# Two decoder layers on one core: another order and lead of each engine's calls in four attention stages

## The diff under test

In each of the four stages the loops of PE, DVE, ACT and POOL get another order of calls and other leads; the calls themselves stay. All loops now begin at tile 0 in step 0, so steps of different engines with the same s need not run at the same time. In the lists below n+k is the lead of a call: in one pass of the loop it works on tile s+k.

In matrix memory the parameters, which one queue loaded ahead of the first context tile, now come on two queues, the first context tile ahead of them, and PE, DVE and ACT wait for them only after their first calls. The diff of its PE loop and loads, and the one wait that changes in memory retrieval:

```diff
--- mlstm, PE
-                pe.wait_ge(loads, 144)
-                pe.wait_ge(ones_by_pool, 1)
-                pe.wait_ge(folded_by_dve, 1)
-                for s in range(-LEAD, TILES):
-                    if 0 <= s + 1 < TILES:
-                        score(s + 1)
-                    if 0 <= s < TILES:
-                        attend(s)
-                    if 0 <= s + LEAD < TILES:
-                        turn(s + LEAD)
-                        gates(s + LEAD)
-                        center(s + LEAD)
-                    if (s + 2) % 4 == 0 and 0 <= (s + 2) // 4 < GROUPS:
-                        turn_floor((s + 2) // 4)
+                for s in range(TILES + 9):
                     if 0 <= s < TILES:
+                        turn(s)
+                    if s == 0:
+                        pe.wait_ge(loads, 144)
+                        pe.wait_ge(ones_by_pool, 1)
+                        pe.wait_ge(folded_by_dve, 1)
+                    if 0 <= s - 9 < TILES:
+                        attend(s - 9)
+                    if (s - 7) % 4 == 0 and 0 <= s - 7 < TILES:
+                        turn_floor((s - 7) // 4)
+                    if 0 <= s - 7 < TILES:
+                        score(s - 7)
+                    if 0 <= s - 1 < TILES:
+                        gates(s - 1)
+                    if 0 <= s - 6 < TILES:
+                        center(s - 6)
--- mlstm, ACT
+                nc.scalar.dma_start(PM[:, :], io["pair_mask"]).then_inc(loads, 16)
+                nc.scalar.dma_start(BIF[:, :], io["b_if"]).then_inc(loads, 16)
+                nc.scalar.dma_start(CENTER[:, :], io["center"]).then_inc(loads, 16)
+                nc.scalar.dma_start(RST[:, :], io["resets"]).then_inc(loads, 16)
+                nc.scalar.dma_start(SELP[:, :, :], io["select_pos"]).then_inc(loads, 16)
--- mlstm, SP
+                context_in(0)
+                nc.sync.dma_start(WIF[:, :, :], io["w_if"]).then_inc(loads, 16)
+                for n in range(1, ROWS):
+                    context_in(n)
+                nc.sync.dma_start(SELN[:, :, :], io["select_neg"]).then_inc(loads, 16)
+                nc.sync.dma_start(NMT[:, :], io["neg_causal_key"]).then_inc(loads, 16)
+                nc.sync.dma_start(LNB[:, :], io["ln_scale"].to_broadcast([128, 256])).then_inc(loads, 16)
+                for n in range(ROWS, TILES):
+                    context_in(n)
--- infini, DVE, raw_norms
-                    if n >= 2:
-                        dve.wait_ge(relevance_by_pe, n - 1)
+                    if n >= 1:
+                        dve.wait_ge(relevance_by_pe, n)
```

More of the change, by code:

```diff
@@ L1931, in center @@
                 def center(n):
+                    pe.wait_ge(turned_by_act, n + 1)
                     if n >= 1:
@@ L2067, in finish @@
                     nc.vector.tensor_tensor(rows(n), rows(n), T1[b][:, :, :].rearrange("p h d -> p (h d)"), ALU.add).then_inc(residual_by_dve, 1)
[L2069 to L2073, removed]
-                    if 0 <= s - 1 < TILES:
[L2075 to L2085, removed]
+                for s in range(TILES + 13):
+                    if s == 2:
+                        dve.wait_ge(loads, 144)
+                        nc.vector.tensor_tensor(WIF[:, 2:4, :], WIF[:, 2:4, :], WIF[:, 4:6, :], ALU.add).then_inc(folded_by_dve, 1)
+                    if 0 <= s < TILES:
+                        statistics(s)
+                    if (s - 9) % 4 == 0 and 0 <= s - 9 < TILES:
+                        gates((s - 9) // 4)
+                    if 0 <= s - 10 < TILES:
+                        mask(s - 10)
+                    if 0 <= s - 1 < TILES:
+                        normalize(s - 1)
+                    if 0 <= s - 12 < TILES:
+                        widths(s - 12)
+                    if 0 <= s - 10 < TILES:
+                        product(s - 10)
+                    if 0 <= s - 13 < TILES:
+                        finish(s - 13)
             @block.scalar
@@ L2093, in turned @@
                     nc.scalar.activation(XC[n % KEPT][:, :, :].rearrange("p c t -> p (c t)"), PS[6][:, :], ACT.Copy).then_inc(turned_by_act, 1)
+                    if n == 0:
+                        act.wait_ge(loads, 144)
+                        act.wait_ge(ones_by_pool, 1)
                     for par in range(2):
@@ L2143, in lift @@
                     nc.scalar.activation(HQ[b][:, :, :], H[b][:, :, 0:16], ACT.Square).then_inc(squared_by_act, 1)
[L2145 to L2151, removed]
-                    if 0 <= s < TILES:
[L2153 to L2159, removed]
+                nc.scalar.dma_start(PM[:, :], io["pair_mask"]).then_inc(loads, 16)
[3 more added lines that the diff above has]
+                nc.scalar.dma_start(SELP[:, :, :], io["select_pos"]).then_inc(loads, 16)
+                for s in range(TILES + 8):
+                    if 0 <= s < TILES:
+                        turned(s)
+                    if 0 <= s - 7 < TILES:
+                        exponent(s - 7)
+                    if 0 <= s - 1 < TILES:
+                        gates_up(s - 1)
+                    if (s - 4) % 4 == 0 and 0 <= s - 4 < TILES:
+                        log_forget((s - 4) // 4)
+                    if (s - 6) % 4 == 0 and 0 <= s - 6 < TILES:
+                        floors((s - 6) // 4)
+                    if 0 <= s - 6 < TILES:
+                        values_up(s - 6)
+                    if 0 <= s - 8 < TILES:
+                        lift(s - 8)
             @block.gpsimd
@@ L2181, in head_power, with context_in @@
                     nc.gpsimd.tensor_tensor(rs[b][:, :], wide[b][:, :], NEGHALF[:, :], ALU.pow).then_inc(rs_by_pool, 1)
[L2183 to L2187, removed]
+                for s in range(TILES + 12):
+                    if 0 <= s < TILES:
+                        row_power(s)
+                    if 0 <= s - 12 < TILES:
+                        head_power(s - 12)
             @block.sync
             def _(sp):
[L2191 to L2200, removed]
+                def context_in(n):
                     if n >= ROWS:
@@ L2416, in route @@
                     last.then_inc(routed_by_pe, 1)
-                for s in range(-2, TILES + 2):
-                    if 0 <= s + 1 < TILES:
-                        rotate(s + 1)
+                for s in range(TILES + 5):
                     if 0 <= s < TILES:
[L2422 to L2427, removed]
+                        turn_rows(s)
+                    if s == 0:
                         pe.wait_ge(loads, 128)
                         pe.wait_ge(folded_by_dve, 1)
-                    if 0 <= s + 1 < TILES:
-                        score(s + 1)
-                    if 0 <= s < TILES:
-                        attend(s)
-                    if 0 <= s - 1 < TILES:
[L2435 to L2443, removed]
+                    if 0 <= s - 5 < TILES:
+                        route(s - 5)
+                    if 0 <= s - 1 < TILES:
+                        score(s - 1)
+                    if 0 <= s - 3 < TILES:
+                        turn_context(s - 3)
+                    if 0 <= s < TILES:
+                        project(s)
+                    if 0 <= s - 2 < TILES:
+                        attend(s - 2)
+                    if 0 <= s - 3 < TILES:
+                        out_project(s - 3)
+                    if 0 <= s < TILES:
+                        value(s)
+                    if 0 <= s < TILES:
+                        rotate(s)
+                    if 0 <= s - 4 < TILES:
+                        turn_hidden(s - 4)
+                    if 0 <= s - 1 < TILES:
+                        turn_weights(s - 1)
             @block.vector
@@ L2534, in _ @@
[L2534 to L2538, removed]
-                    if 0 <= s - 3 < TILES:
[L2540 to L2544, removed]
-                    if 0 <= s < TILES:
[L2546 to L2554, removed]
+                for s in range(TILES + 7):
+                    if s == 1:
+                        dve.wait_ge(weighed, 64)
+                        for W in (WQ, WK):
+                            for c in range(2):
+                                last = nc.vector.tensor_scalar(W[:, c, :], W[:, c, :], LNW[:, c:c + 1], None, ALU.mult)
+                        last.then_inc(folded_by_dve, 1)
+                        for c in range(2):
+                            last = nc.vector.tensor_scalar(WV[:, c, :], WV[:, c, :], LNW[:, c:c + 1], None, ALU.mult)
+                        last.then_inc(folded_by_dve, 1)
+                        dve.wait_ge(loads, 128)
+                    if 0 <= s < TILES:
+                        statistics(s)
+                    if 0 <= s - 6 < TILES:
+                        mean_square(s - 6)
+                    if 0 <= s - 7 < TILES:
+                        logits(s - 7)
+                    if 0 <= s - 3 < TILES:
+                        soften(s - 3)
+                    if 0 <= s - 2 < TILES:
+                        products(s - 2)
+                    if 0 <= s - 5 < TILES:
```

(108 more changed lines are left out.)

193 lines of the change are left out of this document (89 added, 104 removed).

## The program it belongs to

```python
# matrix memory, 16 heads of 16, sequences of 64; q is the normed row, k = v = ctx
log_f_cum = cumsum(log_sigmoid(x @ Wf + bf)); log_D = log_fg + (x @ Wi + bi)     # x = [q, k, v]
D = exp(log_D - max(log_D)); C = (qh @ kh.T / sqrt(dh)) * D
normalizer = maximum(abs(C.sum(-1)), exp(-max_log_D))
h = (C / (normalizer + EPS)) @ vh; out = layernorm_per_head(h) * ln_scale

# first softmax attention (head of the first mixture of experts)
h = rms(x, w_ln1); q, k = rope(h @ wq + bq, h @ wk + bk); v = h @ wv + bv
x = x + softmax(q @ k.T * HEAD_DIM ** -0.5, causal) @ v @ wo; logits = rms(x, w_ln2) @ w_router

# attention with memory retrieval
sigma_q = elu(q) + 1; raw = sigma_q @ memory_norms; w = softmax(raw.mean(-1) over memories)
mem_out = sum(w * (sigma_q @ memories) / clip(raw)); out = (g * mem_out + (1 - g) * local_out) @ w_o.T

# cross attention
scores = Q @ K.T + slope * rel, masked; out = softmax(scores) @ V @ Wo       # K, V from ctx
```

## The kernel as it stood

| | |
|---|---|
| time, median of 3 runs | 6353.45 us (6350.19 to 6357.06) |
| profiled execution, its own time | 6398.69 us |
| its span in the trace | 6396.9 us |
| PE busy | 5836.3 us (91%) |
| DVE busy | 4333.3 us (68%) |
| ACT busy | 3753.7 us (59%) |
| mean granted TensorE clock | 0.964 |
| tiles of matrix memory: last products with the values | 4097.9 to 4395.0 us |
| first softmax attention: first transposes to last router products | 4410.5 to 4797.4 us |
| memory retrieval: first projections to last weight transposes | 5248.9 to 5655.5 us |
| cross attention: first weight transposes to last router products | 5691.6 to 6019.0 us |

### Its profile

How to read it: one execution, slowest core, us unless ns; L and a number is a source line. 1 busy time by engine, 2 the same in 40 slices (tenths; PEclk the granted TensorE clock), 3 DMA queues, 4 the chain that set the end, 5 groups by cost and what they waited for, 6 DMA issues and landing times. The chain is left out here.

```text
span 6396.9 us, 126892 instructions
## 1 busy us (share of the span) xinstructions
PE 5836.3 (91%) x45072; PEld 4550.3 (71%) x45072; DVE 4333.3 (68%) x8987; ACT 3753.7 (59%) x8473; POOL 1931.1 (30%) x2390
## 2 busy tenths in 40 slices
PE   8999999999999999999999999786889989988879
PEld 5777777777777777777777777675665666667546
DVE  5777777777777777777777777566762237766513
ACT  5677766767766776766777666453651434444313
POOL 2333333333333333333333333232113310001233
PEclk9999999999999999999999999887999999999989
DMA  6200000000000000000000000000002255010124
GB/s 209 65 2 6 5 2 6 4 3 6 1 6 7 1 6 6 2 6 6 2 6 5 2 6 1 28 15 28 2 2 78 91 162 172 2 32 15 60 72 154
DMA packets 164245, 205.77 MB, mean 32 GB/s; under 512 B 22891, under 2 KB 149612, under 8 KB 162928
## 3 DMA queue, kind: packets, MB, share of 16 engines
q1 hardware_dynamic: 148592, 159.99, 8.1%
q0 software_dynamic: 12960, 34.63, 1.5%
q10 hardware_dynamic: 2016, 2.37, 0.1%
HBM read 158.14 MB, written 114.16 MB: 43 GB/s over the span
## 5 line engine op out<-in xcount | busy, mean ns | idle before, releaser
L1713 POOL TENSOR_TENSOR gsa_amb<-gsa_aab,gsa_yb 128x256 f32<-128x256 f32 x64 | 59.9, 937 | 867.7 <-ACT gsa_aab L1565 867.7
L1735 POOL TENSOR_TENSOR gsa_ama<-gsa_aaa,gsa_ya 128x256 f32<-128x256 f32 x64 | 62.4, 975 | 803.0 <-ACT gsa_aaa L1634 803.0
L1548 ACT ACTIVATE gsa_gwva<-PSA,gsa_wcv 128x1024 f32<-128x1024 f32 x64 | 71.2, 1113 | 374.9 <-PE PSA L967 374.9
L1624 ACT ACTIVATE gsa_gwvb<-PSA,gsa_wcv 128x1024 f32<-128x1024 f32 x64 | 71.2, 1113 | 295.8 <-PE PSA L1123 295.8
L955 PE MATMUL PSA<-XT,gsa_wa 128*128 128x512 f32 x256 | 150.0, 716 | 46.7 <-issue 38.5
L1719 POOL TENSOR_TENSOR gsa_ssa<-gsa_ssa,gsa_neghalf 128x4 f32<-128x4 f32 x64 | 64.7, 1011 | 304.3 <-DVE gsa_ssa L1350 304.3
L455 ACT ACTIVATE ffn0b_sl<-PSA 128x512 f32<-128x512 f32 x48 | 28.7, 597 | 207.0 <-PE PSA L162 207.0
L1740 POOL TENSOR_TENSOR gsa_ssb<-gsa_ssb,gsa_neghalf 128x4 f32<-128x4 f32 x64 | 64.4, 1007 | 269.2 <-DVE gsa_ssb L1475 269.2
L263 DVE TENSOR_TENSOR ffn0b_hidden<-ffn0b_sl,PSA 128x512 f32<-128x512 f32 x48 | 33.0, 687 | 163.8 <-ACT ffn0b_sl L455 163.8
L2181 POOL TENSOR_TENSOR mlstm_rs<-mlstm_wide,mlstm_neghalf 128x16 f32<-128x16 f32 x32 | 95.3, 2980 | 140.9 <-DVE mlstm_wide L2058 140.9
L1928 PE MATMUL PSA<-mlstm_XC,mlstm_WIF 128*128 128x128 f32 x512 | 95.5, 363 | 45.7 <-ACT mlstm_XC L2093 45.7
(11 more groups left out here) (758 smaller groups left out, 20366.6 us busy)
## 6 DMA issues: line engine op xcount, KB each, us to landing
pairs<-in_blank SPq DMA_DIRECT2D x2, 35904.0 KB, 126.4
ffn0b_XS<-pairs SPq DMA_DIRECT2D x71, 132.0 KB
ffn1b_XS<-pairs SPq DMA_DIRECT2D x71, 132.0 KB
gsa_wa<-in_w_heads SPq DMA_DIRECT2D x16, 512.0 KB, 3.6
X<-in_x SPq DMA_DIRECT2D x8, 512.0 KB, 6.8
mlstm_CX<-in_ctx SPq DMA_DIRECT2D x32, 128.0 KB, 2.1
ffn0b_WGU<-results SPq DMA_DIRECT2D x8, 512.0 KB, 5.3
ffn0b_WD<-results SPq DMA_DIRECT2D x8, 512.0 KB, 6.0
```

## Measured

Faster: a run takes 3.9% less time than it did.

| | before | after |
|---|---|---|
| median | 6355.26 us | 6106.94 us |
| ratio, with its 95% interval | | 0.9609 (0.9592 to 0.9627) |
| profiled execution, its own time | 6398.69 us | 6103.39 us |
| its span | 6396.9 us | 6101.6 us |
| PE busy | 5836.3 us | 5740.8 us |

The change saves 248 us, twice the forecast, and lies outside the range. The profiled execution of before is 43 us above its median: behind the cross attention it took 377.9 us, and 330.1 to 333.0 us in each of the other traces of this study, so only the four stages are compared from here on, not the spans.

A forecast was written before the change was run, and what follows sets the result against it. TensorE was taken to set the pace in all four stages. From 6353 us, 110 us of refilled idle time and 15 us of returned clock were subtracted, giving 6228 us, 8 times in 10 between 6180 and 6292 us.

The forecast's parts named there:

- I take back 75% of the 146 us: 110 us.: All four stages: TensorE stood idle 32.4, 47.5, 30.1 and 35.8 us in steady stretches, together 146; 110 us would come back.
- about 15 us of the 167.60 busy: Matrix memory: granted clock 0.82, others 0.96 to 1.00; fewer gaps return part of it, about 15 us of TensorE's busy time.
- these waits can be filled: TensorE's waits for gate products (29.0 us), router product (19.6), output projection (35.0) and weight transposes (12.0) can be filled, not vanish.
- the weight transposes that the prediction named: Memory retrieval: transposes of the weights account for another 12.0 us of TensorE's waiting, for half of the tiles.
- leaves little slack: First softmax stage: VectorE at 222 of a 253 us floor leaves little slack, as TensorE calls still wait on VectorE chains.
- a loop over it as the way to a slower kernel: Cross-engine loop longer than a tile's TensorE work; half a microsecond per tile gives about 6415 us; chance of slower 0.06.
- about cancel: Shorter fills at the head of matrix memory and two or more extra drain steps per stage about cancel.

## Afterwards

### Why the prediction was wrong

The direction was right, the size was half: 6228 us forecast, 6180 to 6292 as the range, 6106.94 measured.

**The main cause.** In the old orders the engines held each other up: on TensorE and VectorE calls stood in the same step right behind, or behind something slower than, the call that freed their operand or their accumulator bank. The new orders change that on several engines together, and TensorE's idle time over the four stages falls from 257 to 105 us, its busy time by 91 us. In the two softmax stages no part of the change that was tried does it alone: with TensorE's new order only, the first softmax attention took 551 us for 387 and the cross attention 463 for 348; with ScalarE's new order added, 347 and 352; with one VectorE call moved as well, 328 and 325; with everything 312 and 288. In the cross attention none of the gain came before VectorE's order changed too. In retrieval VectorE's new order alone gave 13 us, TensorE's and VectorE's together all 49. Not tried: VectorE's order alone in the softmax stages, and TensorE's alone in retrieval.

**Failed: "I take back 75% of the 146 us: 110 us."** The 146 us were TensorE's idle time in one steady stretch of each stage. By their matmul counts these stretches hold 104 of the 128 tiles; taken to all tiles the idle time was 183 us, an estimate, and 257 us with the heads and tails of the stages. 152 us came back, by the same estimate 149 of them in the steady tiles. The share was a little low as well, 82% for 75%: in three of the four stages nearly all came back (0.0 to 3.1 us of idle left in the steady stretch), in matrix memory 45% per tile (1.67 us before, 0.92 after).

**Failed, and the larger miss: "about 15 us of the 167.60 busy" for the clock.** TensorE's busy time was taken as fixed work, but for matrix memory. It fell in all four stages, by 91 us. With dead transposes in the gaps of the kernel before, and every semaphore wait in place, the kernel became 34 us faster, and the busy time of the useful matmuls fell by an estimated 64 us: a gap can cost its own length, and then again in the matmuls after it, which run at the lower clock. What made the rest of the 91 us is not shown. The Trainium skill, in "Perfetto Trace Analysis", section "Matmul Optimizations", says that the engine scales its power with its use and that matmuls should run back to back in batches; the run with dead transposes agrees, as the granted clock of matrix memory rose from 0.80 to 0.88 by dead work alone.

**Right for the wrong reason: "these waits can be filled" by putting each consumer a step later or other matmuls in front of it.** They were filled, but that alone does not bring the time. With just that done to three of the waits that the profile names, the kernel became 56 us slower: matrix memory gained 20 us with its idle time nearly as before, retrieval lost 40 and the cross attention 28, where the wait went from the output projection to the value products, which waited 39.2 us of 280 for VectorE. The fourth wait, of the router product in the first softmax attention, had no other matmuls of the kernel put in front of it by themselves in any run. Distance between the calls is a needed part all the same: with a TensorE call put back right behind the call that it depends on, in the kernel after, three stages lost 17 to 26 us each (in retrieval this was the output projection, not the weight transposes that the prediction named). The Trainium skill, in "Perfetto Trace Analysis", section "Optimization Strategies", advises to work on the engines that block the critical path while TensorE waits; the cross attention agrees, where moving VectorE's copy of the logits ahead gave 28 us.

**Half right: VectorE in the first softmax attention "leaves little slack", and a loop over it as the way to a slower kernel.** With TensorE's order alone the stage took 551 us, and the rotation waited 48.0 us of 450 for VectorE's products; that this one loop made the 551 us is not shown, as other waits grew too. With VectorE's own new order VectorE is busy for 216.87 of 240 us there, and TensorE for 236.90: it is tight, and it fits.

**Right in the sum, not in its parts: shorter fills at the head of matrix memory and the extra drain "about cancel".** By the estimate above, the heads and tails inside the stages kept 72 of 74 us of idle time. The head of matrix memory did not get shorter: from the last products of the stage before to the first gate products it took 16.2 us before the change and 16.1 us after it.

Open: how matrix memory's 59 us split. The gates one tile later gave 20 us, VectorE's finish two calls later none alone and with the gates 13 in all, finish put back cost 26, dead work in the gaps gave 19. Its old and new loops were not mixed by engine, as the waits for the floors tie them together.

### What to carry to other kernels

A wait in front of the busiest engine tells where the slack of a loop shows, not which call closes the loop: before taking it as a price, follow the loop through the other engines' written orders, above all to the call that frees a shared accumulator bank, and expect that the next loop can lie close behind. Orders of engines that feed each other are one design, to be changed together and judged together; a part of a good one can be far worse than the old (387 to 551 us here). Take the idle time of a steady stretch to all the tiles of its stage before a share of it is forecast, and where the granted clock is under full, a gap can cost more than its length.

### What the runs showed of the hardware

In the kernel before, the granted clock fell in or right behind some waits of one to three microseconds, and not others. The timeline of TensorE in matrix memory of the kernel before, the gate products of two tiles, and in its cross attention, the output projections of two tiles:

```profile
4181.88 2.05 PE L1928 MATMUL PSA<-mlstm_XC,mlstm_WIF 128*128 128x128 f32 x16 [1.07 <-ACT mlstm_XC L2093]
...
4191.62 3.78 PE L1928 MATMUL PSA<-mlstm_XC,mlstm_WIF 128*128 128x128 f32 x16 [2.88 <-ACT mlstm_XC L2093]
...
5866.67 2.04 PE L3384 MATMUL PSA<-cross_WO,cross_cT 128*128 128x256 f32 x4 [1.18 <-ACT cross_cT L3556]
...
5877.98 1.13 PE L3384 MATMUL PSA<-cross_WO,cross_cT 128*128 128x256 f32 x4 [1.03 <-ACT cross_cT L3556]
```

The windows around the last two:

```profile
5866.00:5870.40 4.40, 3.73 (x23) 2.72 (x23) 1.44 (x6) 0.62 (x2) 0.03 (x1) 0.61 0.01 4
5877.30:5880.10 2.80, 2.12 (x24) 1.56 (x24) 1.04 (x4) 0.63 (x2) 0.00 (x0) 1.00 0.00 0
```

The same four matmuls took 2.04 us in a stretch with a granted clock of 0.61 and 1.13 us in one with 1.00, after waits of nearly the same length (1.18 and 1.03 us). In matrix memory the clock was 1.00 behind the wait of 1.07 us (4181.8 to 4184.0 us) and 0.50 behind that of 2.88 us (4191.6 to 4195.4). So the lower of the two levels (1.2 GHz for 2.4) can set in behind gaps that look harmless, in some tiles and not in others, and adding useless matmuls to a kernel can make it faster: 6316.13 us for 6350.17.
